# Folding keys and values in fp32 instead of split fp16, in a windowed-attention kernel

**Profiler page.** The page is one execution under the profiler, slowest core; times in us unless marked ns, Lnnn a source line. Parts: engine busy times, 40 slices in busy tenths (PEclk is TensorE's granted clock), DMA queues, the critical chain, the costliest instruction groups (busy, mean ns, idle before and its releaser), DMA issues.

```text
span 608.0 us, 22197 instructions; the slowest of 8 cores (599.2 to 608.0 us)
## 1 busy us (share of the span) xinstructions
PE 408.2 (67%) x10151; PEld 332.9 (55%) x7783; DVE 490.2 (81%) x867; ACT 286.1 (47%) x578; POOL 330.5 (54%) x618
## 2 busy tenths in 40 slices
PE   0001000000268999999989989899998899899984
PEld 0000000000146887788768868787887787688764
DVE  2688988899736898898969988888998888699873
ACT  0000000000035777667657767667776667577741
POOL 7000000000076788787858886777887778668820
PEclk9999999999978999999989999999999999899996
DMA  8999999999605799797868796999779889959754
GB/s 232 321 352 343 346 331 345 343 341 347 232 2 125 174 216 254 198 239 210 211 174 242 216 231 182 211 238 224 207 233 220 206 226 195 222 165 250 175 148 141
DMA packets 81866, 140.88 MB, mean 232 GB/s; under 512 B 9570, under 2 KB 58980, under 8 KB 75620
## 3 DMA queue, kind: packets, MB, share of 16 engines
q1 hardware_dynamic: 80640, 138.45, 81.9%
q10 hardware_dynamic: 1124, 1.01, 0.7%
HBM read 76.50 MB, written 25.17 MB: 167 GB/s over the span
## 4 chain that ended last, share of the span: by engine, by line
PE 60%; issue 5%; DVE 2%; SPq 2%; POOL 1%; ACT 1%; DMA 1%; POOLq 0%; ACTq 0%; DVEq 0%
PE ps L638 46%; PE ps L647 9%; PE ps L758 4%; SPq L226 1%; DMA vw<-folded_v 1%; DVE folded_v L509 1%; DVE x_buf L538 1%; POOL pooled_b L306 1%; ACT folded_k L596 0%; DVE pl L532 0%; ACT kv L589 0%; SPq L217 0%; ACT folded_v L604 0%; DVE total L521 0%; POOL pooled_a L306 0%
## 5 line engine op out<-in xcount | busy, mean ns | idle before, releaser
L596 ACT ACTIVATE folded_k<-ps 128x1024 f32<-128x1024 f32 (+1 forms) x128 | 96.8, 808 | 91.2 <-PE ps L638 91.2
L478 DVE BATCH_NORM_STATS2 stats<-stat_x 128x6 f32<-128x512 f32 x192 | 116.8, 676 | 28.3 <-DMA stat_x<-stat_source 28.2
L582 ACT ACTIVATE kh_a<-pooled_a 128x128 f16<-128x128 f32 x64 | 19.9, 311 | 191.8 <-POOL pooled_b L306 191.5
L638 PE MATMUL ps<-ph,vw 96*128 96x64 f16 (+1 forms) x2048 | 94.3, 198 | 4.3 <-issue 2.6
L638 PEld LDWEIGHTS ps<-ph,vw 96*128 96x128 f16 (+1 forms) x2048 | 79.4, 106 | 26.7 <-issue 24.4
L509 DVE TENSOR_TENSOR folded_v<-ps,folded_v 128x768 f16<-128x768 f32 (+1 forms) x128 | 87.2, 723 | 2.6 <-ACT folded_v L604 2.5
L502 DVE SCALAR_TENSOR_TENSOR kv<-ps,kv 128x384 f16<-128x384 f32 x64 | 35.7, 558 | 62.4 <-ACT kv L589 62.4
L647 PE MATMUL ps<-pl,vw 96*128 96x64 f16 (+1 forms) x1024 | 84.3, 195 | 0.0
L350 POOL TENSOR_TENSOR rstd<-spread,power 128x2 f32<-128x2 f32 x1 | 0.7, 722 | 151.4 <-DVE spread L492 151.4
L604 ACT ACTIVATE folded_v<-ps 128x768 f16<-128x768 f32 (+1 forms) x128 | 76.3, 648 | 11.9 <-PE ps L638 4.9
L638 PE MATMUL ps<-part,same_group 128*128 128x1 f32 x2 | 0.6, 363 | 115.3 <-DVE part L441 115.3
(11 more groups left out here) (106 smaller groups left out, 1083.8 us busy)
## 6 DMA issues: line engine op xcount, KB each, us to landing
stat_x<-stat_source SPq DMA_DIRECT2D x48, 1024.0 KB, 21.5
vw<-folded_v SPq DMA_DIRECT2D x384, 96.0 KB, 3.7
x_buf<-x SPq DMA_DIRECT2D x64, 384.0 KB, 6.2
y<-x_buf SPq DMA_DIRECT2D x64, 384.0 KB, 4.3
wkv<-Wkv ACTq DMA_DIRECT2D x1, 384.0 KB, 13.1
wq<-Wqt ACTq DMA_DIRECT2D x1, 256.0 KB, 17.1
wo<-Wo ACTq DMA_DIRECT2D x1, 192.0 KB, 8.5
out_bias<-out_bias_hl ACTq DMA_DIRECT2D x8, 0.4 KB, 6.3
```

The costliest lines, as they stand in the source:

```text
L478: last = nc.vector.bn_stats(stats[span][:, at:at + 6], stat_x[k][:, BN * b:BN * b + BN])
L582: nc.scalar.activation(kh_a[k][:], pooled_a[k][:], ACT.Copy)
L596: last = nc.scalar.activation(to, given, ACT.Copy)
L638: return nc.tensor.matmul(o, left, right, start=start, stop=stop, skip_group_check=True)
```

**Timings so far.**

- median of 3 runs: 608.66 us (608.51 to 612.22)
- profiled execution: 609.73 us, slowest core's span 608.0 us
- TensorE busy (matmul / weight load): 408.2 / 332.9 us
- VectorE, ScalarE, GpSimd busy: 490.2, 286.1, 330.5 us
- chain that ended last: TensorE 60%, of it 46% in the plain matmul helper (L638)

**Reference program.**

```python
q = (xq @ Wq + bq).reshape(...)              # 64 tokens of a window
k = (xd @ Wk + bk).reshape(...)              # xd: 2 x 2 maxima, 16 of a window
v = (xd @ Wv + bv).reshape(...)
attn = einsum('hbwpc,hbwqc->hbwpq', q * scale, k) + bias   # masked at the edges
out = einsum('hbwpq,hbwqc->hbwpc', softmax(attn), v)
out = out.reshape(...) @ Wo + bo
return x + out
```

**Change tried.** The projected keys and values are copied once, in fp32, to kv32. Each fold is then one fp32 matmul with the fp32 weights, where it was three in fp16. VectorE's step for the low half is gone, and what waited for it waits for ScalarE's copy. The values of heads 4 and 5 are folded together with the keys of heads 4 and 5, into halves of two banks that these keys don't use; the values of heads 0 to 3 still come after the copy of the folded keys. The fp16 splits of Wq and Wo at the start are gone, and the nine warm-up matmuls have 384 columns instead of 512.

```diff
-VALUE_SLOTS = (2, 4, 3, 5, 0, 1)
+VALUE_SLOTS = (4, 2, 3, 5, 0, 1)
 def value_columns(h):
-    return P_X + BANK * h if h < 4 else P_X + BANK * (h - 2) + PX
+    slot = VALUE_SLOTS.index(h)
+    return P_X + 2 * BANK + PX * slot if slot < 4 else P_X + BANK * h
...
-        kv16 = pair("kv16_", [128, 2, KV], F16)
+        kv32 = pair("kv32_", [128, KV])
...
-            def low_keys_values(n):
-                dve.wait_ge(a_kv, n + 1)
-                nc.vector.scalar_tensor_tensor(kv16[n % 2][:, 1], acc(P_K, KV), 1.0 / UP, kv16[n % 2][:, 0],
-                                               ALU.mult, ALU.subtract).then_inc(v_kv, 1)
...
-                nc.scalar.activation(kv16[n % 2][:, 0], acc(P_K, KV), ACT.Copy, scale=1.0 / UP).then_inc(a_kv, 1)
+                nc.scalar.activation(kv32[n % 2][:], acc(P_K, KV), ACT.Copy, scale=1.0 / UP).then_inc(a_kv, 1)
...
-            terms = ((0, 0), (0, 1), (1, 0))
+            def folded_key(n, h, part):
+                rows = head_rows(h, 0)
+                chunk, at = (0, 0) if h < 4 else (1, 256)
+                return mm(acc(key_columns(h) + 128 * part, KEYS), wq32[rows, chunk, 128 * part:128 * part + 128],
+                          kv32[n % 2][rows, at:at + KEYS], start=True, stop=True)
+
+            def folded_value(n, h):
+                rows = head_rows(h, CB)
+                chunk, at = (0, 128) if h < 4 else (1, 256)
+                return mm(acc(value_columns(h), C), kv32[n % 2][rows, at:at + KEYS], wo32[rows, chunk],
+                          start=h != BIASED, stop=True)
 
             def fold_keys(n):
-                kv = kv16[n % 2]
-                pe.wait_ge(v_kv, n + 1)
+                pe.wait_ge(a_kv, n + 1)
                 if n:
                     pe.wait_ge(v_fv, 2 * n)
-                for turn in TURNS:
-                    for part in range(2):
-                        for step, (sw, sk) in enumerate(terms):
-                            times = mm_loaded if step == 1 else mm
-                            for h in turn:
...
+                for part in range(2):
+                    for h in TURNS[0]:
+                        folded_key(n, h, part)
+
+                for h in TURNS[1]:
+                    folded_value(n, h)
+                for part in range(2):
+                    for h in TURNS[1]:
+                        last = folded_key(n, h, part)
                 last.then_inc(p_fk, 1)
 
             def fold_values(n):
-                kv = kv16[n % 2]
-                pe.wait_ge(v_kv, n + 1)
                 pe.wait_ge(a_fk, n + 1)
...
-                for turn in TURNS:
-                    for step, (sk, sw) in enumerate(terms):
-                        times = mm_loaded if step == 1 else mm
-                        for h in turn:
...
+                for h in TURNS[0]:
+                    last = folded_value(n, h)
                 last.then_inc(p_fv, 1)
```

More of the change, by code:

```diff
@@ L138, in attention_kernel @@
         wkv32, wkv16 = sb("wkv32", [128, 2, KV]), sb("wkv16", [128, 4, KV], F16)
-        wq32, wq16 = sb("wq32", [128, 2, PX]), sb("wq16", [128, 4, PX], F16)
-        wo32, wo16 = sb("wo32", [128, 2, C]), sb("wo16", [128, 4, C], F16)
+        wq32, wo32 = sb("wq32", [128, 2, PX]), sb("wo32", [128, 2, C])
         value_bias = sb("value_bias", [128, 2])
@@ L190, in attention_kernel @@
         v_half, v_pool = sem("v_half"), sem("v_pool")
-        v_kv, v_fv, v_max, v_sum, v_inv, v_p, v_y = (
-            sem(n) for n in ("v_kv", "v_fv", "v_max", "v_sum", "v_inv", "v_p", "v_y"))
+        v_fv, v_max, v_sum, v_inv, v_p, v_y = (
+            sem(n) for n in ("v_fv", "v_max", "v_sum", "v_inv", "v_p", "v_y"))
         p_kv, p_fk, p_fv, p_s, p_sub, p_t, p_av = (
@@ L406, in constants @@
                 dve.wait_ge(s_weight, 16 * 3)
-                for w32, w16 in ((wo32, wo16), (wkv32, wkv16), (wq32, wq16)):
+                for w32 in (wo32, wkv32, wq32):
                     done(nc.vector.tensor_scalar(w32[:], w32[:], UP, None, ALU.mult))
-                    done(nc.vector.tensor_copy(w16[:, 0:4:2, :], w32[:]))
-                    done(nc.vector.tensor_tensor(w16[:, 1:4:2, :], w32[:], w16[:, 0:4:2, :], ALU.subtract))
+                done(nc.vector.tensor_copy(wkv16[:, 0:4:2, :], wkv32[:]))
+                done(nc.vector.tensor_tensor(wkv16[:, 1:4:2, :], wkv32[:], wkv16[:, 0:4:2, :], ALU.subtract))
                 dve.wait_ge(s_const, 16 * 5)
@@ L549, in _ @@
                     pool_keys(j + 4)
-                if inside(j + 2):
-                    low_keys_values(j + 2)
                 if inside(j):
@@ L583, in high_keys, with move_keys_values @@
                 nc.scalar.activation(k_b[k][0:CB], pooled_b[k][0:CB], ACT.Copy).then_inc(a_keys, 1)
-            def high_keys_values(n):
+            def move_keys_values(n):
                 act.wait_ge(p_kv, n + 1)
@@ L628, in _ @@
                 if inside(j + 2):
-                    high_keys_values(j + 2)
+                    move_keys_values(j + 2)
                 if inside(j + 1):
@@ L665, in keys_values @@
                 if n:
-                    pe.wait_ge(v_kv, n)
+                    pe.wait_ge(a_kv, n)
                 if n >= 5:
@@ L726, in score_bias @@
                     pe.wait_ge(a_exp, n)
-                pe.wait_ge(v_kv, min(n + 2, STEPS))
+                pe.wait_ge(a_kv, min(n + 2, STEPS))
                 o = of_scores()
@@ L795, in _ @@
             for _ in range(WARM):
-                mm(acc(P_X, 512), wq16[:, 0, 0:CA], wq16[:, 0:2].rearrange("p s c -> p (s c)"), True, True)
+                mm(acc(P_X, KV), wkv16[:, 0, 0:CA], wkv16[:, 0], True, True)
             for j in range(-2, STEPS + 3):
```

**Effect.** The kernel now needs 2.9% less time.

The kernel after takes 591.46 us (591.18 to 593.32), ratio to the kernel before 0.9706, 95% interval 0.9658 to 0.9754. The profiled execution took 591.44 us; its slowest core's span is 589.7 us in place of 608.0. That is a gain of 2.9% where about 5% was forecast. Times of kernels here are medians of the executions in which neither die was slowed, and ratios compare these alone.

The account below looks back on a forecast made before the run. TensorE was taken to bound the kernel, with DMA close behind; cheaper folds were to save 0.5 us a step, 64 x 0.5 = 32 us, giving 577 us, range 559 to 603, with chance 0.80 of faster by over 1%.

Parts of the forecast that it names:

- TensorE bounds the steps: Steady part, 46 steps of 6.52 us: TensorE, busy 282.54 of 300 us, was taken as the bound.
- the sum: Whole kernel: 0.5 us of TensorE's time saved a step, 64 x 0.5 = 32 us in all.
- next in line: Steady part: DMA engines 86% busy, 5.6 us a step, close behind TensorE but leaving room for the gain.
- An fp32 matmul costs about two passes: Folds on TensorE: one over 96 columns shows 250 ns against 217 for fp16 over 128; two passes rather than four.
- the folds save 0.5 us of TensorE a step: Folding keys with two values 0.62 us for about 0.78; folding values about 0.3 for 0.6 to 0.9.
- the 0.9 us that the forecast also went by: Folding values before the change: upper end of the 0.6 to 0.9 us that about 0.3 us was to replace.
- The rival: Folds: 18 fp32 matmuls not side by side take over 2 us, not about 1.5; about 640 us; slower-by-over-1% chance 0.11.
- VectorE's 0.56 us for the low half of keys and values: VectorE's step for the low half goes, 0.56 us a step; VectorE falls to 5.0 us, not taking the gain back.
- the ring of waits through the shared banks: Fold keys, 1.51 us copy, fold values, copy, 1.36 us subtraction: shortens by about 0.5 us, not taking the gain back.

**Why the direction was right by luck and the size was not.**

The main cause. TensorE bounds the steps before and after, and its work in a step did not get shorter: the median step is 6.08 us before and 6.13 us after, worked out from the starts of the scores in the timeline. The change is 2.9% faster because TensorE no longer stops to wait for its own instructions. Between 190 and 570 us its matmuls show 17.7 us of idle time before, ended by nothing that the profile names, up to 2.97 us in one piece, and 1.9 us after; on all eight cores it is 13.2 to 17.8 us before and 1.3 to 3.1 us after. Over 55 steps the time above the median step falls from 21.9 to 5.0 us; with the longer median (55 x 0.05 = 2.8 us) that makes the 14.1 us by which those steps got shorter (356.3 to 342.2), of 18.3 us in the spans. Most of the rest is at either end: 1.3 us in the last five steps, and 2.0 in the first three, where the granted clock between 165 and 190 us was 0.73 before and 1.00 after; no run shows that the change did that.

- *TensorE bounds the steps, so the sum is TensorE's.* Right. After the change it is busy 299.64 of 300 us. DMA, at a share of 0.93, was not next in line: with 366 of the 384 small transfers of the folded values left out, the share falls to 0.39 and the median step stays at 6.13 us.
- *An fp32 matmul costs about two passes, and the folds save 0.5 us of TensorE a step.* This is the term that failed. The scores' group in the trace was read as 16 matmuls; it is the 8 fp32 matmuls of 8 windows, with two records each, as the 24 records of 12 fp32 key folds show. So the real price is twice that. Folding the keys went from 0.78 to 1.09 us, and folding the remaining values in the median step from 0.64 to 0.54 us (the 0.9 us that the forecast also went by holds idle time): no time was saved. With the values of all six heads folded together, two heads' 192 columns cost 0.33 us, 1.7 ns a column, and the fp32 key folds alone, 4 rounds of 128 columns in 1.09 us, cost 2.1 ns a column; the fp16 key folds before had 12 such rounds in 0.78 us, 0.5 ns a column. That is three to four times as much, so one fp32 matmul costs more than the three fp16 ones that it replaces. The Trainium skill, "FP8 and Floating Point Precision", section "TensorE Precision Notes", counts four passes for true FP32; this trace is near it, with 1.7 to 2.1 against 0.5 ns a column.
- *The rival, that fp32 matmuls on 32 rows do not run side by side.* It did not come about. The fold of the keys takes 1.09 us with the values of two heads beside it and 1.09 us without. That placing carries the change: with those values put behind the others again, the step is 6.45 us and the kernel takes 614.91 us, 0.998 of the kernel before.
- *VectorE's 0.56 us for the low half of keys and values doesn't bound the step, and the ring of waits through the shared banks takes nothing back.* Nearly true of the kernel before: without this step of VectorE, and with all fp16 matmuls kept, it takes 604.75 us, 1.2% less. No longer true of the fp32 folds. The scores' bias must wait until the projection has been read out of a bank that both use. Folding the values lay between and all but hid VectorE's read: in the median step the bias began 0.04 us after the matmul ahead of it. That fold became 0.10 us shorter. With VectorE's subtraction put back into the fp32 kernel the bias begins 0.20 us after that matmul, the step is 6.32 us and the kernel takes 606.88 us, 0.992 of the kernel before: most of the gain is gone.
- *What the sum left out.* TensorE's idle time was given no part in the sum, though the trace before shows 17.46 us of it in 300. These gaps are instructions that arrived late, as the packets of the trace show. TensorE has 18383 records before (matmuls, weight loads and semaphore instructions), and its instruction queue moved 72 packets of 16 KiB; after, 17168 records and 67 packets: about 256 records to a packet. With TensorE's records counted in order of start, all 161 gaps of the eight cores before end at the same three neighbouring places of a block of 256, 1.2 to 2.5 us after an instruction packet landed. In the slowest core 23 of 66 packets left a gap, and 21 of these 23 gaps stand before a matmul that waits for nothing. The Trainium skill, "Runtime: NRT & Kernel Launch", section "Instruction fetch mechanics", has instructions fetched through a DMA queue in 16 KiB blocks, at a cost "mostly hidden". The trace agrees with the size (72 packets, 1.18 MB before; 67 after) and less with the second: 43 of the 66 packets before left no gap, and the other 23 cost 17.7 us.
- *What makes them late, and what changed.* Transfers have a part in it: with most of the small ones left out of the kernel before and TensorE's work unchanged, a packet takes 1.08 us in the slowest core's median in place of 1.32, the gaps fall from 17.7 to 7.3 us and the kernel takes 595.68 us, 0.972 of its time, as much as the change brings. In the fp32 kernel without those transfers the slowest core has no gap. The fp32 folds have the other part: on any core, kernels that fold in fp32 have at most 3.1 us of gaps, and those that fold in fp16 and keep the transfers at least 12.1. The packets are no quicker after the change (1.47 us), but 256 of TensorE's records last 5.95 us in the median, where they lasted 5.46 before, gaps taken out. So there is more time for the next packet.

What stays open is which property of the fp32 folds keeps the instructions in time: that TensorE's pace is slower on average (5.95 us for 256 records in place of 5.46), or that its folds no longer use up 60 records in 0.78 us. The number of packets alone is not it: the fp32 kernel with 17 more instructions a step moved 71 packets and had no gap, but at 6.92 us a step, 6.29 us for 256 records. No run holds the mean pace and the dense stretches apart.

So the forecast's 5% was 0.5 us of TensorE's work a step, which was not saved; the 2.9% are another 0.3 us a step, of standing still, which the forecast did not have. That the time fell, and into the forecast range, was luck.

**What to carry to other kernels.**

Before a group's count is used as a number of instructions, divide it by the matmuls that the program has there: fp32 matmuls left two records each here, and taking records for matmuls halved their price and turned a small loss into a forecast gain. Idle time of the busiest engine that is ended by "issue" is a term of the sum like any other, and worth a look at where it lies: here it came every 256 records or a multiple of that, just after a packet of instructions had landed, and it went without any work going. A step hidden on another engine should be priced again in the changed order: 0.56 us that cost nearly nothing before cost 0.19 us a step once the work that covered it had become shorter.

**What was not expected of the hardware.**

- All 161 gaps of TensorE before, over eight cores, end at the same three neighbouring places of a block of 256 records, 1.2 to 2.5 us after an instruction packet landed.
- TensorE stood still for 2.97 us in the middle of a fold, and its granted clock was then 0.50 for the next 3 us: one gap made a step of 10.48 us out of 6.08.
- Two heads' fp32 matmuls of 192 columns on rows 64 to 127 took no time at all beside fp32 matmuls on rows 0 to 63 (1.09 us with and without), and 0.33 us when folded behind the other values.
- Waits on semaphores long passed are not free on TensorE: 34 waits, 17 instructions, made a step 0.79 us longer (6.92 against 6.13), 46 ns for each added instruction.
